# A second layer norm whose root is multiplied per token instead of broadcast, and weight remainders moved to GpSimd

## What was changed

The second layer norm no longer makes normed channels. The stages `diag2` and `bc2` are gone: GpSimd's product on the diagonals, TensorE's product with ones and VectorE's multiplication by the repeated root. The gate's matmuls and the turning of the rows read the centred values `xc` instead, and no longer wait for the root; the root, one number for each token, is multiplied into the logits where VectorE copies them out of PSUM, and into the rows by a new GpSimd stage `scale`, in place, behind ScalarE's copy of them. In the list `xrows` now comes ahead of `gate`. The remainders of the weights of the last three experts are subtracted by GpSimd instead of VectorE, with a semaphore of their own. The plan is made anew from the new lists.

```diff
@@ -63,11 +63,12 @@
     if _k % 2:
         MIX[f"Wo{_k // 2}"] = (dict(pe=0.65, dve=0.4), [(f"AV{_k}", "dve")])
-POST = {f"{s}2": (d, [(f"{a}2", b) for a, b in needs]) for s, d, needs in NORM}
-POST["bc2"] = (dict(pe=1.7, dve=0.6), [("diag2", "pool")])
-POST["gate"] = (dict(pe=0.3, dve=0.9, act=0.1), [("bc2", "dve")])
+POST = {f"{s}2": (d, [(f"{a}2", b) for a, b in needs]) for s, d, needs in NORM[:3]}
+POST["root2"] = (dict(dve=1.2), [("var2", "dve")])
+POST["xrows"] = (dict(pe=0.45, act=0.5), [("mean2", "dve")])
+POST["gate"] = (dict(pe=1, dve=0.9, act=0.1), [("mean2", "dve"), ("root2", "dve")])
 POST["pick"] = (dict(dve=1.3), [("gate", "dve")])
-POST["xrows"] = (dict(pe=0.45, act=0.5), [("bc2", "dve")])
+POST["scale"] = (dict(pool=1.1), [("xrows", "act"), ("root2", "dve")])
 POST["rank"] = (dict(pe=1.2, dve=2), [("pick", "dve")])
...
@@ -77,7 +78,8 @@
 
 LAST_USE = {("norm", "dve"): ("norm", "act"), ("norm", "act"): ("normhi", "pool"), ("normhi", "dve"): ("v", "dve"),
-            ("bc1", "dve"): ("bc1", "pool")}
+            ("bc1", "dve"): ("bc1", "pool"), ("mean2", "dve"): ("gate", "pe"),
+            ("xrows", "act"): ("scale", "pool")}
 HOP = 0.13
...
@@ -138,6 +140,8 @@
         for p, s in in_order(name):
             engines, needs = stages[s]
+            late = [x for x in needs if s == "gate" and x[0] == "root2"]
+            needs = [x for x in needs if x not in late]
             last = [(name if a in stages else list_of(a), p, a, b) for a, b in needs]
...
@@ -174,6 +178,8 @@
                     more.append(("pre", p, f"{s[0]}{int(s[1]) - 1}", "dve") if s[1] != "0" else
                                 ("pre", p - 1, f"{s[0]}{HT - 1}", "dve"))
+                if engine == "dve":
+                    more += [(name, p, a, b) for a, b in late]
                 if p and (s, engine) in LAST_USE:
...
@@ -184,7 +190,7 @@
         after = [("post", NP - 3, "table", "dve"), ("conv", NP - 1, "bc1", "pool"), ("conv", NP - 1, "proj", "dve")]
         after += [("weights", NP - 1, f"W{e - 2}", "dve")] * (e >= 2) + [("pre", NP - 1, "k3", "dve")] * (e >= OWN)
-        after += [("post", NP - 2, "xrows", "act")] * (e > OWN)
+        after += [("post", NP - 2, "scale", "pool")] * (e > OWN)
         put("sync", "weights", NP - 1, f"W{e}", 4, after)
...
@@ -192,7 +198,7 @@
         put("act", "weights", NP - 1, f"W{e}", 1.5, [("weights", NP - 1, f"W{E - 1}", "sync")]
             + [("post", NP - 1, "mean2", "dve")] * (e == E - 1))
-        put("dve", "weights", NP - 1, f"W{e}", 1.8, [("weights", NP - 1, f"W{e}", "act")])
+        put("pool", "weights", NP - 1, f"W{e}", 3.8, [("weights", NP - 1, f"W{e}", "act")])
     for n in range(PREPARE):
...
@@ -585,6 +592,17 @@
 
             def l0(p, s):
+                if s[0] == "W":
+
+                    e = int(s[1:])
+                    (first, last), raw = weights_of(e), raw_of(e)
+                    for n in range(2):
+                        pool.wait_ge(wf_hi_ready, 3 * e + n + 1)
+                        g.tensor_tensor(out=first[:, 2 * n + 1, :], in0=raw[n], in1=first[:, 2 * n, :].bitcast(f32),
+                                        op=ALU.subtract).then_inc(late_split, 1)
+                    pool.wait_ge(wf_hi_ready, 3 * e + 3)
+                    g.tensor_tensor(out=last[:, :, 1, :], in0=raw[2].rearrange("p (n d) -> p n d", n=FC),
+                                    in1=last[:, :, 0, :].bitcast(f32), op=ALU.subtract).then_inc(late_split, 1)
                 if s == "normhi":
...
@@ -605,16 +623,22 @@
                     g.tensor_tensor(out=t_lo[n], in0=stream[:, pair_slice(p)], in1=t_hi[n].bitcast(f32),
                                     op=ALU.subtract).then_inc(ln_tlo[n], 1)
-                if s in ("diag1", "diag2"):
-
-                    n = int(s[-1]) - 1
-                    pool.wait_ge(ln_root[n], p + 1)
-                    g.tensor_tensor(out=diag[n], in0=ident[:].unsqueeze(1).to_broadcast([128, TT, 128]),
+                if s == "diag1":
+
+                    n = 0
+                    pool.wait_ge(ln_root, p + 1)
+                    g.tensor_tensor(out=diag, in0=ident[:].unsqueeze(1).to_broadcast([128, TT, 128]),
                                     in1=rs[:, n, 0, 4:8].unsqueeze(2).to_broadcast([128, TT, 128]),
-                                    op=ALU.mult).then_inc(ln_diag[n], 1)
+                                    op=ALU.mult).then_inc(ln_diag, 1)
                 if s == "bc1":
                     pool.wait_ge(ln_hi_ready, p + 1)
-                    g.tensor_tensor(out=ln_lo, in0=ln[0], in1=ln_hi.bitcast(f32), op=ALU.subtract).then_inc(ln_lo_ready, 1)
+                    g.tensor_tensor(out=ln_lo, in0=ln, in1=ln_hi.bitcast(f32), op=ALU.subtract).then_inc(ln_lo_ready, 1)
+                if s == "scale":
+
+                    pool.wait_ge(l1_xc, p + 1)
+                    pool.wait_ge(l1_rs, p + 1)
+                    g.tensor_tensor(out=xs_sb[:], in0=xs_sb[:], op=ALU.mult,
+                                    in1=rs[:, 1, 0, 4:8].unsqueeze(2).to_broadcast([128, TT, C])).then_inc(l1_xs, 1)
                 if s.startswith("cols"):
...
@@ -761,7 +785,7 @@
 
                         act.wait_ge(xs_out, 16 * p)
-                    a.copy(xs_sb[:], bank_of(p, s)[:].rearrange("p (t c) -> p t c", t=TT)).then_inc(l1_xs, 1)
+                    a.copy(xs_sb[:], bank_of(p, s)[:].rearrange("p (t c) -> p t c", t=TT)).then_inc(l1_xc, 1)
 
...
@@ -972,6 +996,9 @@
                     ready(s)
                     n = int(s[-1]) - 1
+                    if n and p:
+
+                        stage_done(dve, p - 1, "gate")
                     v.tensor_tensor(out=xc[n], in0=stream[:, pair_slice(p)], in1=bank_of(p, s)[:],
...
@@ -985,16 +1012,20 @@
                     n = int(s[-1]) - 1
                     root_step(root_of(n)[1], root_of(n))
-                if s in ("diag1", "diag2"):
-                    n = int(s[-1]) - 1
-                    root_step(rs[:, n, 0, 4:8], root_of(n), ln_root[n])
-                if s in ("bc1", "bc2"):
-                    ready(s)
-                    n = int(s[-1]) - 1
-                    if s == "bc1" and p:
+                    if n:
+                        if p:
+
+                            dve.wait_ge(l1_xs, p)
+                        root_step(rs[:, n, 0, 4:8], root_of(n), l1_rs)
+                if s == "diag1":
+                    root_step(rs[:, 0, 0, 4:8], root_of(0), ln_root)
+                if s == "bc1":
+                    ready(s)
+                    n = 0
+                    if p:
 
                         dve.wait_ge(ln_lo_ready, p)
-                    v.tensor_tensor(out=ln[n], in0=xc[n], in1=bank_of(p, s)[:], op=ALU.mult).then_inc(ln_out[n], 1)
+                    v.tensor_tensor(out=ln, in0=xc[n], in1=bank_of(p, s)[:], op=ALU.mult).then_inc(ln_out, 1)
                 if s[0] in "qk":
...
@@ -1030,7 +1061,9 @@
                 if s == "gate":
                     ready(s)
-                    v.tensor_copy(logits[:], bank_of(p, s)[:, 0:TT * E].rearrange("p (t e) -> p t e", t=TT)).then_inc(l1_logits, 1)
+                    dve.wait_ge(l1_rs, p + 1)
+                    v.tensor_tensor(out=logits[:], in0=bank_of(p, s)[:, 0:TT * E].rearrange("p (t e) -> p t e", t=TT),
+                                    in1=rs[:, 1, 0, 4:8].unsqueeze(2).to_broadcast([128, TT, E]), op=ALU.mult).then_inc(l1_logits, 1)
                     dve.wait_ge(l1_logits, p + 1)
...
@@ -1282,12 +1315,12 @@
                     for t in range(TT):
                         i = m.matmul(o[:, t:t + 1], sq[n][:, t * 128:(t + 1) * 128], inv_c_col[:, 0:1], start=True, stop=True)
-                if s in ("bc1", "bc2"):
+                if s == "bc1":
 
                     n = int(s[-1]) - 1
-                    pe.wait_ge(ln_diag[n], p + 1)
+                    pe.wait_ge(ln_diag, p + 1)
                     for t in range(TT):
-                        i = m.matmul(o[:, t * 128:(t + 1) * 128], ones_f[:], diag[n][:, t], start=True, stop=True)
+                        i = m.matmul(o[:, t * 128:(t + 1) * 128], ones_f[:], diag[:, t], start=True, stop=True)
                 if s[0] in "qk":
...
@@ -1321,12 +1354,13 @@
                                 start=hg == 0, stop=hg == 1)
                 if s == "gate":
-                    pe.wait_ge(ln_out[1], p + 1)
+                    pe.wait_ge(ln_xc[1], p + 1)
                     for t in range(TT):
-                        i = m.matmul(o[:, t * E:(t + 1) * E], ln[1][:, t * 128:(t + 1) * 128], wg_sb[:], start=True, stop=True)
+                        i = m.matmul(o[:, t * E:(t + 1) * E], xc[1][:, t * 128:(t + 1) * 128], wg_sb[:], start=True, stop=True)
                 if s == "xrows":
+                    pe.wait_ge(ln_xc[1], p + 1)
                     for t in range(TT):
-                        i = m.transpose(o[:, t * C:(t + 1) * C], ln[1][:, t * 128:(t + 1) * 128], ident[:])
```

(29 more changed lines are left out.)

## The computation

```python
def _ln_t(v, eps=1e-05):
    m = jnp.mean(v, axis=-1, keepdims=True)
    s = jnp.var(v, axis=-1, keepdims=True)
    return (v - m) / jnp.sqrt(s + eps)
...
    t = _to_tokens(x)
    t = t + _L1_attn_ref(_ln_t(t), ...)
    t = t + _L1_ffn_ref(_ln_t(t), ...)
...
def _L1_ffn_ref(x, Wg, W, V, W2):
    gate_logits = jnp.einsum('bsd,de->bse', x, Wg)
    topv, topi = jax.lax.top_k(gate_logits, K)
    w = jax.nn.softmax(topv, axis=-1)
    gw = jnp.sum(w[..., None] * jax.nn.one_hot(topi, E, dtype=x.dtype), axis=-2)
    y = jnp.zeros_like(x)
    for e in range(n_experts):
        h = jax.nn.silu(jnp.einsum('bsd,df->bsf', x, W[e])) * jnp.einsum('bsd,df->bsf', x, V[e])
        y = y + gw[..., e:e + 1] * jnp.einsum('bsf,fd->bsd', h, W2[e])
    return y
```

## Baseline

| | before |
|---|---|
| median of three runs | 454.4 us (453.71 to 456.13) |
| span of the profiled execution | 452.7 us |
| TensorE matmul, busy | 347.0 us (77%) |
| VectorE, busy | 309.1 us (68%) |
| ScalarE, busy | 238.7 us (53%) |
| GpSimd, busy | 213.0 us (47%) |

### Its profile

One profiled execution on the slowest core, in us unless ns is written; L12 is line 12 of the kernel. 1 busy time (PEld: TensorE's weight loads), 2 busy tenths in 40 slices (PEclk: granted clock), 3 DMA queues, 4 the chain that ended last, 5 costly groups with the idle time before them and its releaser, 6 DMA issues.

```text
span 452.7 us, 7322 instructions
## 1 busy us (share of the span) xinstructions
PE 347.0 (77%) x2055; PEld 271.3 (60%) x2056; DVE 309.1 (68%) x852; ACT 238.7 (53%) x619; POOL 213.0 (47%) x236
## 2 busy tenths in 40 slices
PE   0164787989999998896888744327999999999924
PEld 0153666767767675664655533325888888888812
DVE  3762457877787769878466763863877777778816
ACT  1032158789898687796667633102544444444404
POOL 5121244565575368437624450054466666667320
PEclk9996569989999699998756755555999999999975
DMA  5100000000000000005020335001011111110026
GB/s 136 16 1 0 0 1 1 2 1 1 2 0 1 0 3 25 0 3 162 1 70 2 92 100 179 25 0 35 29 46 39 36 39 39 36 42 20 16 80 200
DMA packets 19437, 16.76 MB, mean 37 GB/s; under 512 B 4778, under 2 KB 16306, under 8 KB 19408
## 3 DMA queue, kind: packets, MB, share of 16 engines
q1 hardware_dynamic: 16912, 12.21, 9.0%
q0 software_dynamic: 2496, 4.21, 3.2%
HBM read 12.66 MB, written 4.65 MB: 38 GB/s over the span
## 4 chain that ended last, share of the span: by engine, by line
PE 55%; DVE 12%; issue 11%; ACT 10%; POOL 6%; DMA 4%; SPq 1%; POOLq 0%; ACTq 0%; DVEq 0%
PE bank L1195 9%; PE bank L1406 8%; PE bank L1197 8%; PE bank L1196 8%; PE bank L1272 6%; ACT p L740 4%; PE bank L1396 4%; PE bank L1306 4%; PE bank L1315 3%; PE bank L1284 2%; DMA pt<-ys_dram 1%; DVE nmax L1013 1%; POOL o_lo L627 1%; PE bank L1343 1%; ACT neg_hi L730 1%
## 5 line engine op out<-in xcount | busy, mean ns | idle before, releaser
L632 POOL TENSOR_TENSOR p<-p,rinv 128x512 f32<-128x512 f32 x64 | 66.4, 1040 | 72.3 <-DVE rinv L1019 72.2
L740 ACT ACTIVATE p<-bank,nmax 128x256 f32<-128x256 f32 x128 | 60.0, 479 | 10.1 <-DVE nmax L1013 8.0
L649 POOL DMA_INDIRECT ys_dram<-diag,out_row x39 | 39.4, 1010 | 37.5 <-PE bank L1360 22.3
L1272 PE MATMUL bank<-ident,p 128*128 128x128 f32 x256 | 47.0, 313 | 7.0 <-ACT pt L750 4.2
L642 POOL DMA_INDIRECT ln<-xs_dram,in_row x39 | 40.0, 1027 | 20.2 <-issue 11.0
L799 ACT ACTIVATE p<-bank 128x512 f32<-128x512 f32 x39 | 23.3, 598 | 49.7 <-PE bank L1197 49.7
L750 ACT COPY pt<-bank 128x512 f32<-128x512 f32 x64 | 37.8, 591 | 16.3 <-PE bank L1272 16.3
L1149 DVE SCALAR_TENSOR_TENSOR p<-p,bank 128x512 f32<-128x512 f32 x39 | 26.8, 687 | 27.9 <-ACT p L799 27.9
L1013 DVE TENSOR_REDUCE nmax<-bank 128x2 f32<-128x512 f32 x64 | 42.9, 670 | 0.8 <-PE bank L1306 0.7
L1272 PEld LDWEIGHTS bank<-ident,p 128*128 128x128 f32 x256 | 32.2, 158 | 18.5 <-ACT pt L750 8.0
L1306 PE MATMUL bank<-wf 64*128 64x256 f32 x128 | 31.9, 349 | 10.8 <-ACT p L740 10.5
(11 more groups left out here) (268 smaller groups left out, 980.1 us busy)
## 6 DMA issues: line engine op xcount, KB each, us to landing
pt<-ys_dram SPq DMA_DIRECT2D x4, 512.0 KB, 5.8
stream<-in_x SPq DMA_DIRECT2D x4, 256.0 KB, 3.4
xs_dram<-w_raw SPq DMA_DIRECT2D x4, 256.0 KB, 2.2
p<-in_L_ffn_W SPq DMA_DIRECT2D x4, 256.0 KB, 4.9
pt<-in_L_ffn_W SPq DMA_DIRECT2D x4, 256.0 KB, 3.8
out<-stream SPq DMA_DIRECT2D x4, 256.0 KB, 2.2
xc<-in_L_ffn_W SPq DMA_DIRECT2D x3, 256.0 KB, 3.0
sq<-in_L_ffn_V SPq DMA_DIRECT2D x3, 256.0 KB, 3.2
```

Source lines behind the costliest of these rows:

```text
L632: g.tensor_tensor(out=p1[:, u % P_BUFS], in0=p1[:, u % P_BUFS], op=ALU.mult, in1=rinv1[:, u, :].unsqueeze(2).to_broadcast([128, KT, HW])). ...
L649: g.indirect_dma_start(ys_dram, bass.IndirectOffsetOnAxis(ap=out_row[:, n:n + 1], axis=0), y_tok[:, n % XBUFS], None, bounds_check=ROWS - ...
L740: a.activation(p1[:, u % P_BUFS, q], sc[:, q], ACT.Exp, bias=nmax1[:, u, q:q + 1], accum_out=sum1[:, u, q:q + 1]).then_inc(l1_exp, 1)
L1272: i = m.transpose(o[:, at:at + 128], p1[:, u % P_BUFS, q, k * 128:(k + 1) * 128], ident[:])
```

## Expected

The prediction took the end to be bound by the last pair's routing chain behind the attention, with TensorE nearly full around it. Savings of 2.5, 3 and 1.5 us sum to 7 us: 447.4 us, range 441.0 to 453.0.

## On the chip

Slower: a run takes 1.6% more time than it did.

The kernel after takes 462.56 us (median; 461.51 to 464.99) against 455.26 us (453.71 to 456.85) before: 1.65% slower, ratio 1.0165 with a 95% interval of 1.0126 to 1.0204. The profiled execution, the longest of the four (464.99 us), has a span of 463.2 us against 452.7.

What follows compares the result with a forecast made beforehand.

Steps and rivals of the forecast that it cites:

- saved broadcast products: First three pairs, TensorE nearly full: each saves a broadcast of 1.16 us, of which 1.5 us together were counted.
- The last pair's routing: Behind the attention: logits 8 us earlier, but column blocks wait for nine remainders on GpSimd, so 2.5 us remain.
- The third pair's table: Its blocks and table, ahead of the last pair's output projection on TensorE, should be out of the way: about 3 us.
- strongest way to the other side: Remainders 1.58 us each, blocks no earlier; scaling and softmax products wait in the attention, 3 us worse: 457.5; slower 0.08.

## Review

### Why the prediction was wrong

The prediction gave 447.4 us, 7 us faster; the kernel takes 462.56 against 455.26, 7.3 us slower.

**The main cause.** Taking stages out made the plan put all engines' work in a new order, and in the kernel after TensorE's clock is at its lower level for longer in the attention. In the stretch from the last pair's convolution sum to the sum behind its last output projection, the granted clock is 0.50 for 86 us of 141.5, against 44 us of 127.9 before. TensorE is busy 122.1 us there instead of 107.9, with 24 of TensorE's instructions fewer and about the same idle time (19.4 and 20.0 us). What the engine did before the clock fell is in the trace: at 165.5 us it begins to wait 1.70 us for a score bank, since VectorE's subtraction of four numbers lasts 1.24 us beside a GpSimd subtraction, and the following 21 us run at half clock; before, the full clock held there from 157 to 211 us. The falls at 218, 231 and 245 us also come at or just behind waits, of 1.07 to 1.67 us. The kernel after with useless products put into six of its waits takes 454.7 us, ratio 0.9955 (0.9910 to 1.0001) instead of 1.0165, and even its longest execution has 56 us at 0.50 instead of 86: the waits, through the clock, are what cost the time. The work of before, only planned with shorter assumed lengths, takes 466.5 us, ratio 1.0242 (1.0160 to 1.0324): an order alone can cost this much. That the new order carries the whole loss is not shown, as all work of the change in the old order had a median of 459.3 us against 454.6.

The Trainium skill (TensorE: Matmul & The Clock Gate, section HAM oscillation) describes a kernel whose waits for DMA between groups of products throw the clock back to its lower level. The trace agrees in kind, though the waits here are shorter than those that the section tells of and are for other engines: the waits' sum did not grow, the time at 0.50 did.

**The step that failed.** The prediction took the attention's length as fixed but for 1.5 us of saved broadcast products, and gave the new order no price there except as a rival of 3 us. The stretch of the attention became 13.6 us longer in the traces (141.5 us instead of 127.9). The saved products are real, 24 instructions, but their time does not show under the clock.

**The last pair's routing, 2.5 us saved by the forecast: 2.3 us measured, but by luck.** The forecast had the logits 8 us earlier, and a lead that GpSimd uses up, since its column blocks (comparisons for the table of slots) wait for nine weight remainders. The logits came 8.3 us earlier, counted from the sum behind the last output projection, and the remainders ended 22.1 us after it (22.7 forecast). But it was not the remainders that the blocks waited for: the slots, forecast at 17.2 us, came at 22.8, and GpSimd stood idle 0.82 us until then. The way from logits to slots took 11.7 us instead of 5.6, as VectorE's short operations ran beside the remainders: two comparisons of 128x32 took 2.43 us instead of 0.42. The two delays happened to be alike in size. The Trainium skill (SBUF — State Buffer, section Who interferes with whom) says that a VectorE instruction with two inputs in SBUF and a GpSimd instruction that reads SBUF block each other, and that the one issued second waits. The trace agrees, with 1.24 us for a subtraction that alone takes 0.17. With the norm's half alone, remainders left on VectorE, the way from the sum to the first gather of the experts' rows is 30.5 us, against 32.5 with both halves, 34.8 before and 35.4 with the remainders' half alone. So by these single traces the norm's half earned 4.3 us and the move to GpSimd gave 2 us of it back.

**The third pair's table, 3 us saved by the forecast: in part.** The forecast expected the third pair's column blocks and table to be out of the way of the last output projection, and they are: from the last mixing product (attention times values) to the sum it takes 2.7 us instead of 7.0. But that is mostly work moved forward, since the table now stands inside the attention with 1.9 us of products and a wait of 1.49 us for the blocks, where the wait was 3.64. So about 2.2 us of the 4.3 are a shorter wait, and what came before had already lost 18.3 us.

**The forecast's strongest way to the other side** named the new order, but as 3 us of waits between GpSimd's scaling and the softmax, and remainders of 1.58 us each. The sign was right; the size and the way (the clock) were not, and the remainders took 1.27 us at most.

What stays open: which moved stage matters most, and how the loss divides between the order and the lost broadcast products. All work of the change in the old order ran from 451.4 to 466.7 us, median 459.3, ratio 0.9973 (0.9908 to 1.0037) by the four shortest of eleven executions. With useless products in the place of the lost broadcast it ran from 449.9 to 462.6 us, median 453.1, ratio 0.9928 (0.9879 to 0.9977); whether those products steady the clock was not separated from chance.

### What to carry to other kernels

When a change takes stages out of a kernel whose order is computed, compare the new order with the old one first: here the way to the end of the attention grew by 14.0 us in the traces, and the parts behind it shrank by 3.5. Read the granted clock by stretch beside the busy time: fewer products with the same idle time took 14 us more. An engine that looks free is not free for its neighbour: beside nine subtractions on GpSimd, three of VectorE's short operations (two of 128x32 in 0.42 us together, one in 0.19) took about six times as long, so a move off VectorE pays only where VectorE has no chain to run meanwhile.

### What the runs showed of the hardware that was not expected

Useless products in six waits of 1.1 to 1.8 us took the kernel after from 462.6 to 454.7 us: filling a wait of TensorE can cost less than leaving it.

Waits are not the only thing ahead of a fall. In the kernel before and after alike the clock fell to 0.50 at 150 us, behind nine microseconds in which TensorE had no wait, and no run here shows why; the windows row of the kernel after ahead of the fall:

```profile
141.00:150.00 9.00, 9.00 (x70) 6.83 (x69) 6.03 (x17) 7.02 (x19) 3.32 (x3) 1.00 0.00 0
```

One kernel's executions spread with the clock, too, though not strictly: the kernel before ran with a mean granted clock of 0.846 in a span of 450.6 us, of 0.877 in 451.3 us and of 0.823 in 458.5 us.
